# The last pass over the tokens beside the last eight pair blocks, with rows that finish the output themselves

## The chip, the core and the metric

The kernel runs on one core of a Trainium2 chip. The metric is the time of one execution in device microseconds (us); lower is better. TensorE (PE) multiplies, VectorE (DVE) and ScalarE (ACT) work on tiles of 128 partitions, GpSimd (POOL) adds a little and issues the indirect DMAs (gathers and scatters by a list of row numbers), and SyncE (SP) issues the plain DMAs. All DMAs share 16 DMA engines.

## The reference, cut to what matters

Two layers work on 4096 tokens of 256 floats (4 x 1024 x 256). Each layer adds `s * silu(ffn(xn))` to `x`, where `xn` is the normalized `x` and `s` the output of an attention-like part. The change touches the end of the second layer:

```
gate_scores = softmax(xn @ Wg + bg)                      # 8 experts
topk_scores, topk_idx = top_k(gate_scores, 2)            # two experts for each token
topk_scores = topk_scores / (sum(topk_scores) + 1e-08)
y_e   = gelu(xn @ W1[e] + b1[e]) @ W2[e] + b2[e]         # 256 -> 1024 -> 256
g     = silu(sum over the two chosen experts of topk_scores * y_e)
x     = x + s * g                                        # the output
```

So each token has two results, of its first and of its second choice; their weighted sum goes through silu, is multiplied by `s` and added to `x`.

## The kernel before

The work of every engine is written out by a plan: a list of steps in one order (`schedule0` for the first layer, `schedule1` for the second). Each engine walks the list and issues the steps that are its own, in that order, and semaphores hold them together. So the place of a step in the list sets what stands ahead of it on each engine, on SP's and POOL's DMA queues too.

In the second layer the 8192 token-expert pairs are sorted by expert into blocks: 32 pair blocks of 256 rows and 7 single blocks of 128 rows (for the remainders of the experts), 39 in all, the singles last. For block `n` the steps are:

- `load_rows1`: POOL gathers the block's rows of `xn` (128 rows for each DMA, tile `xg`), two blocks ahead. `load_weights`: SP loads the expert's weights (tile `WE`, 2180 KB, three buffers), three blocks ahead, once the second product that last used the buffer has been evacuated.
- `w1`: PE multiplies the transposed rows with W1 in eight pieces into three PSUM banks in turn, and ACT applies gelu to each piece (`hT`). `xg_turn`: PE transposes the rows of the next block, ACT copies them (`xgT`). `w2`: PE multiplies with W2 into bank 5, and DVE adds the bias and evacuates the bank (`y1`, six buffers). There is one bank 5, so `w2` of a block needs `y1` of the block before.
- `y1_out`: POOL puts the 128 rows of each tile where the list `result_of` says, into `result1` (row `t` for the first choice of token `t`, row 4096 + `t` for the second).

In the first 16 blocks the attention-like part runs beside them (`spectra`, `bind`, `magnitudes`, `inverse`). Spectra of chunks that were computed ahead are saved to DRAM and loaded again (tile `Z`); `inverse` stores `s` to DRAM.

After block 19 SP loads all of `x` and `s` again (`load_xs`: 16 loads of 512 KB). The step `last` is the last pass: SP waits until every put has landed, loads the two results of all tokens (`both`, eight quarters of 512 tokens, two loads of 512 KB each), and for each quarter ACT multiplies the first result with its weight (`weigh`), DVE adds the second times its weight (`mix`), ACT applies silu, DVE multiplies with `s` and adds `x`, and SP stores the quarter to `out`. A quarter is a tile of 128 partitions x 4 x 256.

## Time and profile before

| | |
|---|---|
| median of 3 runs | 1212.1 us (1210.1 to 1212.15) |
| the profiled execution | 1211.69 us |
| its span (first to last instruction) | 1209.6 us |
| PE busy | 1040.9 us, 86% |
| DVE busy | 641.2 us, 53% |
| ACT busy | 525.8 us, 43% |
| POOL busy | 367.2 us, 30% |
| DMA | 208.65 MB, mean 173 GB/s |

The busy times are sums over stages with different limits, so they don't tell what bounds the end of the kernel; that is read from the views of the trace by stage, from who waits for whom, and from the chain of work that ended last. The times of the views are microseconds from the start of the span.

### The profile page before, as it was taken

The numbers are of one execution on the slowest core, as the hardware profiler recorded it, in microseconds if no ns is written. First come the engines' busy times: TensorE is split into PE (matmuls) and PEld (weight loads), VectorE is DVE, ScalarE is ACT, GpSimd is POOL, SyncE is SP. The second block draws the span as 40 slices with busy tenths as digits, with TensorE's granted clock in tenths as the row PEclk, the third lists the DMA queues.
The fourth block names the chain that finished last, engine by engine and source line by source line (L and its number), as shares of the span: only waits on it lengthen the run. The fifth ranks groups of instructions, "written<-read, shape, count | busy, mean of one in ns | idle before, by whom it ended". The sixth has DMA issues, their size and how long they took to land.

```text
span 1209.6 us, 16520 instructions
## 1 busy us (share of the span) xinstructions
PE 1040.9 (86%) x6152; PEld 890.7 (74%) x6152; DVE 641.2 (53%) x1379; ACT 525.8 (43%) x1078; POOL 367.2 (30%) x352
## 2 busy tenths in 40 slices
PE   3463899999999993889799999999999999999940
PEld 3342778888888872578688788888888888888940
DVE  7562786776777766786787565647400000000018
ACT  4321465545545536631644554445222223332445
POOL 1055244545545450001333323223222222331200
PEclk9776999999999997987899999999999999999975
DMA  9912403444443427526266352525554984555948
GB/s 296 254 63 77 132 27 102 128 134 126 129 126 95 132 83 242 181 86 249 71 252 253 116 186 106 196 100 197 198 192 183 316 327 181 196 205 204 337 139 285
DMA packets 100911, 208.65 MB, mean 173 GB/s; under 512 B 9850, under 2 KB 86150, under 8 KB 95840
## 3 DMA queue, kind: packets, MB, share of 16 engines
q1 hardware_dynamic: 89264, 176.27, 42.2%
q0 software_dynamic: 11568, 31.34, 7.9%
q8 instruction: 49, 0.80, 0.3%
q14 instruction: 30, 0.25, 0.1%
HBM read 159.86 MB, written 49.75 MB: 173 GB/s over the span
## 4 chain that ended last, share of the span: by engine, by line
PE 67%; DVE 13%; DMA 6%; ACT 6%; SPq 3%; issue 3%; another core or an unknown queue 2%; POOL 0%; POOLq 0%; ACTq 0%; DVEq 0%
PE PS L1185 17%; PE PS L1175 16%; PE PS L1074 6%; PE PS L909 5%; PE PS L959 4%; PE PS L1013 3%; PE PS L968 2%; PE PS L1084 2%; PE PS L1040 2%; PE PS L1051 2%; PE PS L1026 2%; DMA Z<-z_dram 2%; SPq L2205 1%; DVE stats L1207 1%
## 5 line engine op out<-in xcount | busy, mean ns | idle before, releaser
L1175 PE MATMUL PS<-xgT,WE 128*128 128x256 f32 (+1 forms) x1248 | 259.3, 366 | 16.2 <-ACT xgT L1977 8.2
L1990 ACT ACTIVATE hT<-PS,WE 128x256 f32<-128x256 f32 (+1 forms) x312 | 140.1, 455 | 276.6 <-PE PS L1175 267.7
L1175 PEld LDWEIGHTS PS<-xgT,WE 128*128 128x128 f32 x1248 | 221.8, 193 | 46.9 <-ACT hT L1990 9.4
L1185 PE MATMUL PS<-WE,hT 128*128 128x256 f32 x1136 | 251.6, 379 | 0.0
L1185 PEld LDWEIGHTS PS<-WE,hT 128*128 128x128 f32 x1136 | 213.4, 190 | 27.7
L1730 DVE TENSOR_TENSOR y<-PS,WE 128x512 f32<-128x512 f32 (+1 forms) x39 | 25.1, 643 | 364.2 <-PE PS L1185 364.2
L2089 POOL DMA_INDIRECT result<-y,result_of x71 | 71.6, 1009 | 270.4 <-DVE y L1730 260.0
L2078 POOL DMA_INDIRECT xg<-xn_dram,token_of x71 | 73.3, 1033 | 140.8 <-DVE result_of L1646 119.5
L909 PE MATMUL PS<-XT,Wf 128*128 128x256 f32 x384 | 93.4, 401 | 0.0
L909 PEld LDWEIGHTS PS<-XT,Wf 128*128 128x128 f32 x384 | 76.2, 203 | 10.7
L2040 POOL TENSOR_TENSOR sc<-sc,sc_max 128x512 f32<-128x512 f32 x56 | 58.5, 1045 | 74.2 <-DVE sc_max L1368 73.9
L2047 POOL TENSOR_TENSOR prob<-prob,row_sum 128x512 f32<-128x512 f32 x56 | 58.6, 1046 | 60.5 <-DVE row_sum L1380 59.8
L1074 PE MATMUL PS<-rowsT,wgu 128*128 128x160 f32 x512 | 75.6, 301 | 0.0
L1074 PEld LDWEIGHTS PS<-rowsT,wgu 128*128 128x128 f32 x512 | 71.9, 190 | 2.3 <-issue 1.4
L2066 POOL TENSOR_TENSOR MAG<-SQ 128x768 f32<-128x768 f32 x16 | 29.1, 1820 | 129.8 <-ACT SQ L1959 129.8
L898 PE MATMUL PS<-const,XN 128*128 128x128 f32 x128 | 25.7, 330 | 45.9 <-DVE XN L1223 40.2
L959 PE MATMUL PS<-XT,qkv_w 128*128 128x256 f32 x256 | 65.2, 400 | 0.0
L1364 DVE TENSOR_TENSOR sc<-PS,rel 128x512 f32<-128x512 f32 x64 | 43.1, 674 | 36.1 <-remote 21.2
L1378 DVE TENSOR_REDUCE row_sum<-prob 128x8 f32<-128x512 f32 x64 | 43.6, 681 | 27.5 <-ACT prob L1860 20.6
L898 PEld LDWEIGHTS PS<-const,XN 128*128 128x128 f32 x128 | 17.0, 162 | 55.9 <-DVE XN L1223 24.5
L1870 ACT ACTIVATE PT<-PS 128x512 f32<-128x512 f32 x64 | 38.4, 600 | 37.9 <-PE PS L1026 31.0
L959 PEld LDWEIGHTS PS<-XT,qkv_w 128*128 128x128 f32 x256 | 48.7, 201 | 7.9 <-issue 0.4
(238 smaller groups left out, 1588.5 us busy)
## 6 DMA issues: line engine op xcount, KB each, us to landing
WE<-in_experts SPq DMA_DIRECT2D x39, 2180.0 KB
wgu<-in_w_gate SPq DMA_DIRECT2D x32, 256.0 KB, 2.8
wgu<-in_w_up SPq DMA_DIRECT2D x32, 256.0 KB, 3.1
wdn<-in_w_down SPq DMA_DIRECT2D x32, 256.0 KB
both<-result SPq DMA_DIRECT2D x16, 512.0 KB, 8.8
table<-zeros POOLq DMA_DIRECT2D x1, 5160.0 KB, 35.1
rows<-table SPq DMA_DIRECT2D x32, 129.0 KB
X<-in_x SPq DMA_DIRECT2D x8, 512.0 KB, 6.8
```

The source lines that it names most:

```text
L909: m = e.matmul(PS[:, u.bank, part * CH:(part + 1) * CH], Wf[:, n, k, part * P:(part + 1) * P], XT1[:, ch, k, :], start=k == 0, stop=k == K ...
L959: m = e.matmul(PS[:, u.bank, c * UT:(c + 1) * UT], qkv_w[:, k, col:col + P], XT0[:, unit, k, :], start=k == 0, stop=k == KD - 1)
L1074: m = e.matmul(PS[:, u.bank + f, n * CAP:(n + 1) * CAP], wgu0[:, ex % 2, n, k, f * P:(f + 1) * P], rowsT[:, grp % 2, k, j * CAP:(j + 1) * ...
L1175: m = e.matmul(PS[:, FIRST_H_BANK + nth % HR, 0:rows], W1[n % WR][:, k, c * P:(c + 1) * P], xgT[:, n % 2, k, 0:rows], start=k == 0, stop=k ...
L1185: m = e.matmul(PS[:, u.bank, j * D:(j + 1) * D], hT[:, n % 2, c, j * P:(j + 1) * P], W2[n % WR][:, c, :], start=c == 0, stop=c == KF - 1)
L1364: e.tensor_tensor(by_half(sc[:, r, :, :, :]), score_of(PS, s), by_half(rel[:, :, :, :]), ALU.add).then_inc(free[u.bank], 1)
L1378: e.tensor_reduce(row_sum[:, s % RR, :], prob[:, s % PR0, :, :], AX.X, ALU.add).then_inc(row_sum_done, 1)
L1990: e.activation(hT[:, n % 2, c, 0:rows], PS[:, FIRST_H_BANK + (KF * n + c) % HR, 0:rows], ACT.Gelu_apprx_tanh, bias=b1[n % WR][:, c:c + 1], ...
L2040: e.tensor_tensor(by_head, by_head, sc_max[:, s % SR, :].unsqueeze(2).to_broadcast([P, PAIRS, WIN]), ALU.subtract).then_inc(sc_sub_done, 1)
L2047: e.tensor_tensor(prob[:, s % PR0, :, :], prob[:, s % PR0, :, :], row_sum[:, s % RR, :].unsqueeze(2).to_broadcast([P, PAIRS, WIN]), ALU.mu ...
L2078: e.indirect_dma_start(out=xg[:, n % XR, j, :], out_offset=None, in_=xn_dram, in_offset=bass.IndirectOffsetOnAxis(ap=token_of[:, tile:tile ...
L2089: e.indirect_dma_start(out=result1, out_offset=bass.IndirectOffsetOnAxis(ap=result_of[:, tile:tile + 1], axis=0), in_=y1[:, n % YR, j, :], ...
```

## The change

The last pass no longer stands behind the blocks. The single blocks move between pair blocks (blocks 17, 19, ... 29), so that the last eight blocks, 31 to 38, are pair blocks (`EARLY` = 31, `LAST` = 38). The results of blocks 0 to 30 go to `result1` as before and a second time to `other1`, those of 31 to 37 to `other1` alone; both arrays are first filled with zeros, by SP, in 30 of the first layer's expert steps. Beside blocks 31 to 35 the old last pass runs over all tokens, in the quarters that `MIXED_AT` lists for each block (one or two), with `1 + tanh(z/2)` in place of silu: for a token with a row in a late block this output isn't yet right. Three buffers hold `both` and five hold `xs`, so later quarters are loaded as earlier ones are stored.

The 2048 rows of the late blocks finish their tokens themselves. For each row POOL gathers `x`, `s` and the two weights of its token (`late_rows`, tile `fin`) and the result of the token's other choice (`late_other`, from `other1`, once every put of the blocks ahead has landed). DVE scales that (`late_scale`), adds the block's own result times its weight (`late_sum`), ACT takes tanh (`late_gate`), DVE multiplies with `s` and adds `x` (`late_rest`), and POOL scatters the finished rows over `out` (`late_put`), after the stores of all quarters, each block's put after the put before has landed. A token whose two rows are both in late blocks is written twice, the right value last. `late_select` works out which row goes where. The last block's second product is split over banks 5 and 7, one tile each.

`x`, `s` and the weights now stand side by side in one array, `late_dram`, in rows of 514 floats; `weight1` is stored there once by SP, 8 bytes for each token. Some semaphores are merged. The core of the diff:

```diff
-SLOT_TILES = [2] * PAIR_SLOTS + [1] * SINGLE_SLOTS
-SLOT_AT = [sum(SLOT_TILES[:n]) for n in range(len(SLOT_TILES))]
+LATE, FIRST_SINGLE = 8, 17
+BLOCKS = [(2, 2 * n) for n in range(PAIR_SLOTS)]
+for n in range(SINGLE_SLOTS):
+    BLOCKS.insert(FIRST_SINGLE + 2 * n, (1, 2 * PAIR_SLOTS + n))
+SLOT_TILES, SLOT_AT = [tiles for tiles, _ in BLOCKS], [at for _, at in BLOCKS]
 NSLOT = len(SLOT_TILES)
+EARLY, LAST = NSLOT - LATE, NSLOT - 1
+LATE_AT, LATE_TILES = SLOT_AT[EARLY], 2 * LATE
...
-XS_AT = CHUNKS + 3
+XSR, BR = 5, 3
+XS_AT, LATE_ROWS_AT = CHUNKS + 1, CHUNKS + 4
+MIXED_AT = [[0], [1, 2], [3], [4, 5], [6, 7]]
+PUT_AT = {EARLY + 5: (0, 1), EARLY + 6: (2, 3, 4), EARLY + 7: (5, 6)}
...
-        add("w2", n)
+        if n > EARLY:
+            add("late_gate", n - 1)
+            add("late_rest", n - 1)
+        for q in MIXED_AT[n - EARLY] if EARLY <= n < EARLY + len(MIXED_AT) else ():
+            add("weigh", q)
+            add("mix", q)
+        for q in MIXED_AT[n - EARLY] if EARLY <= n < EARLY + len(MIXED_AT) else ():
+            add("gate1", q)
+            add("store", q)
+        for m in PUT_AT.get(n, ()):
+            add("late_put", EARLY + m)
+        if n >= EARLY:
+            add("late_scale", n)
+        if n < LAST:
+            add("w2", n)
+        else:
+            for j in range(2):
+                add("w2_last", j)
...
-        add("y1_out", n)
+        if n < LAST:
+            add("y1_out", n)
+        if EARLY <= n + 1 < NSLOT:
+            add("late_other", n + 1)
+        if EARLY <= n < LAST:
+            add("late_sum", n)
         if n + WR < NSLOT:
             add("load_weights", n + WR)
-        if n == XS_AT:
-            add("load_xs")
+        if XS_AT <= n < XS_AT + XSR:
+            add("load_xs", n - XS_AT)
+        if n + 1 == EARLY:
+            for q in range(BR):
+                add("load_both", q)
+        if n >= LATE_ROWS_AT:
+            for i in range(2):
+                if 2 * (n - LATE_ROWS_AT) + i < LATE_TILES:
+                    add("late_rows", 2 * (n - LATE_ROWS_AT) + i)
+        if n + 2 == EARLY:
+            add("late_select")
...
+        def late_sum(n, j):
+            i = n - EARLY
+            tile = 2 * i + j
+            u = use["w2_last", j] if n == LAST else use["w2", n]
+            w.wait_ge(free[u.bank], u.emptied)
+            w.wait_ge(late_step, late_n.n)
+            e.scalar_tensor_tensor(out=other[:, i % 2, j, :], in0=y1[:, n % YR, j, :], scalar=own_weight[:, tile:tile + 1],
+                                   in1=other[:, i % 2, j, :], op0=ALU.mult, op1=ALU.add).then_inc(late_summed, 1)
+
+        def late_rest(n, some):
+            i = n - EARLY
+            tiles = slice(2 * i + some.start, 2 * i + some.stop)
+            z, gate = other[:, i % 2, some, :], gate_late[:, i % 2, some, :]
+            w.wait_ge(late_gated, tiles.stop)
+            e.scalar_tensor_tensor(out=z, in0=gate, scalar=1.0, in1=z, op0=ALU.add, op1=ALU.mult).then_inc(
+                late_step, late_n.step())
+            w.wait_ge(late_step, late_n.n)
+            e.scalar_tensor_tensor(out=z, in0=z, scalar=0.5, in1=fin[:, tiles, D:2 * D], op0=ALU.mult, op1=ALU.mult).then_inc(
+                late_step, late_n.step())
+            w.wait_ge(late_step, late_n.n)
+            m = e.tensor_tensor(fin[:, tiles, 0:D], fin[:, tiles, 0:D], z, ALU.add)
+            m.then_inc(late_ready, tiles.stop - tiles.start)
...
+            elif what == "late_scale":
+                n, = at
+                i = n - EARLY
+                w.wait_ge(other_in[i % 2], 32 * (i // 2 + 1))
+                for j in range(2):
+                    tile = 2 * i + j
+                    e.tensor_scalar(other[:, i % 2, j, :], other[:, i % 2, j, :], other_weight[:, tile:tile + 1], None,
+                                    ALU.mult).then_inc(late_step, late_n.step())
...
+            elif what == "w2_last":
+                j, = at
+                u = use["w2_last", j]
+                filled_by(u)
+                w.wait_ge(weights_in[LAST % WR], weights1_landed(LAST))
+                w.wait_ge(y_out[LAST % YR], y1_landed(LAST % YR, LAST))
+                e.tensor_tensor(y1[:, LAST % YR, j, :], PS[:, u.bank, 0:D], b2[LAST % WR], ALU.add).then_inc(free[u.bank], 1)
+                w.wait_ge(free[u.bank], u.emptied)
+                late_sum(LAST, j)
+                late_rest(LAST, slice(j, j + 1))
...
+                x_four, s_four = xs[q % XSR][:, 0, :, :], xs[q % XSR][:, 1, :, :]
+                w.wait_ge(gated1, q + 1)
+                w.wait_ge(x_in[q % XSR], 32 + 32 * (q // XSR + 1))
+                e.scalar_tensor_tensor(out=first, in0=second, scalar=1.0, in1=first, op0=ALU.add, op1=ALU.mult).then_inc(
+                    scaled1, 1)
+                w.wait_ge(scaled1, 2 * q + 1)
+                e.scalar_tensor_tensor(out=first, in0=first, scalar=0.5, in1=s_four, op0=ALU.mult, op1=ALU.mult).then_inc(
+                    scaled1, 1)
+                w.wait_ge(scaled1, 2 * q + 2)
+                e.tensor_tensor(x_four, x_four, first, ALU.add).then_inc(out_ready, 1)
...
+        def late_put(n, j):
+            tile = 2 * (n - EARLY) + j
+            w.wait_ge(late_ready, tile + 1 if n == LAST else tile - j + 2)
+            wait_stored(w, QUARTERS)
+            if n > EARLY:
+                w.wait_ge(late_stored, 32 * (n - EARLY))
+            e.indirect_dma_start(
+                out=out, out_offset=bass.IndirectOffsetOnAxis(ap=put_of[:, tile:tile + 1], axis=0), in_=fin[:, tile, 0:D],
+                in_offset=None, bounds_check=T - 1, oob_is_err=False).then_inc(late_stored, 16)
...
+                w.wait_ge(results_zeroed, 16 * 2 * (E0 - 2))
                 for j in range(SLOT_TILES[n]):
                     tile = SLOT_AT[n] + j
+                    for results in (result1, other1) if n < EARLY else (other1,):
+                        e.indirect_dma_start(
+                            out=results, out_offset=bass.IndirectOffsetOnAxis(ap=result_of[:, tile:tile + 1], axis=0),
+                            in_=y1[:, n % YR, j, :], in_offset=None, bounds_check=TOPK * T - 1,
+                            oob_is_err=False).then_inc(y_out[n % YR], 16)
...
+            elif what == "late_other":
+                n, = at
+                i = n - EARLY
+                wait_results1(w, n)
+                w.wait_ge(selected, 1)
+                if i >= 2:
+                    w.wait_ge(late_ready, 2 * (i - 1))
+                for j in range(2):
+                    tile = 2 * i + j
                     e.indirect_dma_start(
-                        out=result1, out_offset=bass.IndirectOffsetOnAxis(ap=result_of[:, tile:tile + 1], axis=0),
-                        in_=y1[:, n % YR, j, :], in_offset=None, bounds_check=TOPK * T - 1,
-                        oob_is_err=False).then_inc(y1_out[n % YR], 16)
+                        out=other[:, i % 2, j, :], out_offset=None, in_=other1,
+                        in_offset=bass.IndirectOffsetOnAxis(ap=other_of[:, tile:tile + 1], axis=0),
+                        bounds_check=TOPK * T - 1, oob_is_err=False).then_inc(other_in[i % 2], 16)
...
+        def zero_results(ex):
+            rows = TOPK * T // (E0 - 2) // P * P
+            first = rows * (ex - 2)
+            rows = rows if ex + 1 < E0 else TOPK * T - first
+            w.wait_ge(filled, 4)
+            for results in (result1, other1):
+                e.dma_start(results[first:first + rows, :].rearrange("(r p) d -> p r d", p=P),
+                            zeros[:, 0:D].unsqueeze(1).to_broadcast([P, rows // P, D])).then_inc(results_zeroed, 16)
...
+        def load_both(q):
+            wait_results1(w, EARLY)
+            if q >= BR:
+                w.wait_ge(out_ready, q - BR + 1)
+            for k in range(TOPK):
+                e.dma_start(both[q % BR][:, k, :, :], result_view[:, k, 4 * q:4 * q + 4, :]).then_inc(both_in[q % BR], 16)
...
+            elif what == "store":
+                q, = at
+                w.wait_ge(out_ready, q + 1)
+                e.dma_start(out_view[:, 4 * q:4 * q + 4, :], xs[q % XSR][:, 0, :, :]).then_inc(stored[q % XSR], 16)
+                if q + BR < QUARTERS:
+                    load_both(q + BR)
+                if q and q - 1 + XSR < QUARTERS:
+                    load_xs(q - 1 + XSR)
```

Three places show how the rows of the engines stand now. On DVE, before, the evacuations of the blocks (`y_163<-PS,WE`) follow each other with nothing between them, and the last pass stands behind the last single block:

```order
L1730 TENSOR_TENSOR y_163<-PS,WE 128x512 x16
L1730 TENSOR_TENSOR y_163<-PS,WE 128x256 x7
L1738 SCALAR_TENSOR_TENSOR both_172<-both_172,weight_55 128x256 x4
L1738 SCALAR_TENSOR_TENSOR both_173<-both_173,weight_55 128x256 x4
L1749 TENSOR_TENSOR both_172<-both_172,xs_164 128x1024
L1751 TENSOR_TENSOR xs_164<-xs_164,both_172 128x1024
```

On DVE, now, in block 32 (a block with two quarters, `both_181` and `both_182`), between the late rest of block 31 and the evacuation of block 32:

```order
L1569 SCALAR_TENSOR_TENSOR other<-other,fin 128x512
L1572 TENSOR_TENSOR fin<-fin,other 128x2x256
L1897 SCALAR_TENSOR_TENSOR both_181<-both_181,weight_55 128x256 x4
L1897 SCALAR_TENSOR_TENSOR both_182<-both_182,weight_55 128x256 x4
L1906 SCALAR_TENSOR_TENSOR both_181<-both_181 128x1024
L1909 SCALAR_TENSOR_TENSOR both_181<-both_181,xs_176 128x1024
L1912 TENSOR_TENSOR xs_176<-xs_176,both_181 128x1024
L1906 SCALAR_TENSOR_TENSOR both_182<-both_182 128x1024
L1909 SCALAR_TENSOR_TENSOR both_182<-both_182,xs_177 128x1024
L1912 TENSOR_TENSOR xs_177<-xs_177,both_182 128x1024
L1872 TENSOR_SCALAR other<-other,other_weight 128x256 x2
L1835 TENSOR_TENSOR y_173<-PS,WE 128x512
```

The mixes, the two stores' three operations each and the late scale now stand ahead of the evacuation that frees bank 5.

On SP, before, the end of the weight loads and the first loads of the last pass:

```order
L2231 DMA WE<-in_experts 128x4360
L2243 DMA both_172<-result 128x4x256 x2
L2243 DMA both_173<-result 128x4x256 x2
L2243 DMA both_174<-result 128x4x256 x2
L2243 DMA both_175<-result 128x4x256 x2
```

On SP, now, in block 32: the stores of quarters 1 and 2, what is loaded behind each, and the weights of block 35:

```order
L2475 DMA out<-xs_176 128x4x256
L2439 DMA both_181<-result 128x4x256 x2
L2431 DMA xs_175<-late_dram 128x4x256
L2432 DMA xs_175<-late_dram 128x4x256
L2475 DMA out<-xs_177 128x4x256
L2439 DMA both_182<-result 128x4x256 x2
L2431 DMA xs_176<-late_dram 128x4x256
L2432 DMA xs_176<-late_dram 128x4x256
L2462 TENSOR_LOAD slot_expert
L2462 ISA x2
L2463 ISA
L2463 DMA WE<-in_experts 128x4360
```

Stores, results and `xs` of the quarters now stand ahead of a block's weights in the same queue.

On POOL, before, the end of the program: one put and one row load for each single block, and three puts:

```order
L2078 DMA xg<-xn_dram,token_of 128x256
L2089 DMA result<-y_163,result_of 8192x256
L2078 DMA xg<-xn_dram,token_of 128x256
L2089 DMA result<-y_163,result_of 8192x256
L2078 DMA xg<-xn_dram,token_of 128x256
L2089 DMA result<-y_163,result_of 8192x256 x3
```

On POOL, now, from the put of block 35 to the end (`y_173` into `other` is `y1_out`, `other<-other` is `late_other`, `out<-fin` is `late_put`):

```order
L2270 DMA other<-y_173,result_of 8192x256 x2
L2293 DMA other<-other,other_of 128x256 x2
L2257 DMA xg<-xn_dram,token_of 128x256 x2
L2236 DMA out<-fin,put_of 4096x256 x4
L2270 DMA other<-y_173,result_of 8192x256 x2
L2293 DMA other<-other,other_of 128x256 x2
L2236 DMA out<-fin,put_of 4096x256 x6
L2270 DMA other<-y_173,result_of 8192x256 x2
L2293 DMA other<-other,other_of 128x256 x2
L2236 DMA out<-fin,put_of 4096x256 x6
```

Thirty indirect DMAs stand in this row, sixteen of them scatters into `out`.

## Rows read from the trace of the kernel before

**Rows 1.** The page: the span.

```profile
span 1209.6 us, 16520 instructions
```

**Rows 2.** Busy time by engine, second experts; columns: stretch, length, engines, PEclk, DMA, GB/s.

```profile
690.00:1163.00 473.00, 469.57 (x2375) 415.54 (x2373) 125.52 (x240) 181.13 (x377) 129.24 (x122) 1.00 0.55 201
```

**Rows 3.** What TensorE waited for, 690 to 1165 us: total, times, longest.

```profile
PE PS L1175 <- DMA WE<-in_experts: 1.8, 1, 1.8
...
PE PS L1161 <- DMA xg<-xn_dram,token_of: 0.5, 1, 0.5
```

**Rows 4.** The chain of waits in order of time: start, us, what.

```profile
621.46 11.26 DMA Z<-z_dram
...
1082.98 6.91 PE PS L1175 x32
...
1090.32 6.91 PE PS L1185 x32
...
1115.35 7.21 DMA xg<-xn_dram,token_of
...
1159.43 3.47 PE PS L1185 x16
...
1164.13 2.07 DMA result<-y,result_of
...
1166.32 0.38 SPq L2243
```

**Rows 5.** Timeline of one pair block: start, us, engine, line, operation [idle before <-releaser].

```profile
1011.34 6.88 PEld L1175 LDWEIGHTS PS<-xgT,WE 128*128 128x128 f32 x32
...
1011.75 0.69 DVE L1730 TENSOR_TENSOR y<-PS,WE 128x512 f32<-128x512 f32 x1 [13.56 <-PE PS L1185]
...
1013.24 1.01 POOL L2089 DMA_INDIRECT result<-y,result_of  x1 [9.28 <-DVE y L1730]
...
1014.56 1.00 POOL L2089 DMA_INDIRECT result<-y,result_of  x1 [0.30 <-issue]
...
1019.10 0.60 ACT L1977 ACTIVATE xgT<-PS 128x512 f32<-128x512 f32 x1
```

**Rows 6.** Busy time in four stretches, columns as in rows 2.

```profile
1014.00:1022.00 8.00, 8.00 (x41) 7.05 (x40) 0.00 (x0) 3.41 (x7) 3.31 (x4) 1.00 0.92 344
...
945.00:970.00 25.00, 25.00 (x122) 22.01 (x121) 1.38 (x2) 6.81 (x14) 5.34 (x6) 1.00 1.07 360
975.00:990.00 15.00, 13.16 (x62) 11.24 (x61) 0.69 (x1) 3.32 (x7) 4.06 (x4) 1.00 1.02 425
...
1171.00:1191.00 20.00, 0.00 (x0) 0.00 (x0) 16.74 (x28) 15.59 (x31) 0.00 (x0) 0.50 1.09 348
```

**Rows 7.** Timeline from the last put to the first quarter, columns as in rows 5.

```profile
1164.13 0.97 POOL L2089 DMA_INDIRECT result<-y,result_of  x1 [6.06 <-DVE y L1730]
...
1171.80 1.70 ACT L2000 ACTIVATE both<-both,weight 128x256 f32<-128x256 f32 x4 [10.44 <-DMA both<-result]
1172.34 1.68 DVE L1738 SCALAR_TENSOR_TENSOR both<-both,weight 128x256 f32<-128x256 f32 x4 [8.98 <-ACT both L2000]
...
1176.41 1.04 ACT L2009 ACTIVATE both<-both 128x1024 f32<-128x1024 f32 x1
```

**Rows 8.** Groups of DVE by shape: busy us, mean ns | idle before.

```profile
L1679 DVE TENSOR_TENSOR PR<-Z 128x512 f32<-128x512 f32 x16 | 11.1, 691 | 0.6
...
L1751 DVE TENSOR_TENSOR xs<-xs,both 128x1024 f32<-128x1024 f32 x8 | 9.8, 1225 | 0.3
```

**Rows 9.** POOL's indirect DMAs by line: duration ns min/median/max, first and last start.

```profile
L2089 POOL DMA_INDIRECT result<-y,result_of x71: 966/997/1156, 605.6 to 1164.1; - x71
...
L2078 POOL DMA_INDIRECT xg<-xn_dram,token_of x71: 998/1035/1333, 569.5 to 1143.5; - x71
```

**Rows 10.** Busy time ahead of the second experts, columns as in rows 2.

```profile
580.00:582.00 2.00, 0.00 (x0) 0.00 (x0) 0.41 (x1) 1.99 (x3) 1.49 (x1) 0.52 0.00 0
...
590.00:592.00 2.00, 2.00 (x10) 1.71 (x10) 1.93 (x6) 0.98 (x3) 0.00 (x0) 0.92 0.00 0
```

268 lines of the change are left out of this document (178 added, 90 removed).

## The prediction

> **What bounds the kernel now.** I read the page first. Its span is 1209.6 us [rows 1], and the profiled execution took 1211.69 us, so 2.1 us lie outside the span; the median of the runs is 1212.1, 0.4 above the execution that I sum against. The busy time of each engine by stretch comes next: over the second experts (690 to 1163 us) TensorE is busy for 469.6 of 473 us, VectorE for 125.5, ScalarE for 181.1 [rows 2]. What TensorE waits for there comes to 2.3 us from DMAs [rows 3]. So these blocks are bound by TensorE, and the others have room. The chain of waits gives a pair block: first product 6.91, second product 6.91, 14.25 from start to start [rows 4], so 0.43 for the transposes between them. The last matmul ends at 1162.90 (1159.43 + 3.47). From there to the end of the span are 46.7 us without a matmul: the last pass. That is all that the change can win, apart from the 2.3.
>
> **What goes.** The 46.7 us. The 1.8 us wait for weights stands right behind the 16 loads of `xs` issued in one go, now spread over five blocks; the 0.5 for rows stands in the seven single blocks in a row, now apart. I count all 2.3 as gone (price if not: 2.3). The last matmul would then end at 1160.6. Eight late blocks are 8 x 14.25 - 0.43 (the last transposes nothing) = 113.6 us, so block 31 starts at 1047.0. I count from there as t.
>
> **What is added ahead of t = 0.** Zeros for two result arrays go out in the first layer (60 stores), each row of blocks 0 to 30 is put twice, `xs`, the late rows and the weights of the choices move. POOL was busy for 129 of 473 us, DMA for 0.55 of the time [rows 2]: that hides them, and without the cover each more put is 1.3 us of POOL [rows 5]. The zeros are 16.8 MB, at 348 GB/s 48 us of DMA time in 30 pieces of 1.6; a piece delays the loads behind it by that much, which the experts' two buffers hide, and without them each piece is a wait. One place has no cover: in the second layer's first blocks the chain goes through reloaded spectra, which land 11.26 us after their issue behind a block's weights [rows 4]. Two more puts are 0.26 MB, at 344 GB/s [rows 6] 0.75 us, at most three times: 0 to 2.3, I take 1.5.
>
> **The late blocks, VectorE's side.** Durations: weighing a quarter 1.70, its mix ends 0.5 later and takes 1.68, the gate 1.05 [rows 7]; a 128x1024 operation 1.22, so a store's three are 3.7; a 512-wide 0.69, so a late rest's three 2.1 [rows 8]; a scale of two 256-wide 0.8, as half a mix; the evacuation `y1` 0.69 [rows 5]; late sum 0.85 and late gate 1.0 as twice a mix and a weighing piece. ScalarE comes to the late gate 8.0 us into a block, behind the eight gelus and the copy of the transposes (1011.34 to 1019.70 in [rows 5]). The second product of block n + 1 may start 7.35 us into it, but needs `y1` of n, and VectorE reaches that only behind late rest, mixes, stores and scale.
>
> Block 31: `y1` of 30 ends at 0.75. The weights of 33 and four puts are 2.75 MB, as much as the 8 us behind the like point moved [rows 5, 6], so they have landed at 10.1. Only then does SP load the first quarters; the first is weighed 5.5 us after its issue (1166.32 to 1171.80 [rows 4, 7]), at 15.6. It is mixed at 17.8, gated at 18.9, stored at 22.6, block 31's other rows are scaled at 23.4, and `y1` starts there and ends at 24.1. The second product of 32 was due at 14.25 + 7.35 = 21.6: late by 2.5. The gelus of 32 stand behind the gate on ScalarE too; its first product stops after three of its eight pieces and is late by the same 2.5, not by more. Block 33 starts at 28.5 + 2.5 = 31.0.
> In the later blocks a chain repeats: late gate (1.0) behind the late sum or the 8.0 us, late rest (2.1), each mix (1.7), each store (3.7), scale (0.8), `y1` (0.7). The weighing hides beside the rest.
> Block 32, two quarters, from 14.25: late sum 24.95, gate 25.95, rest 28.05, mixes to 31.4, stores to 38.8, scale 39.6, `y1` 40.3, due 31.0 + 7.35 = 38.35: late by 1.95, and block 34 starts at 47.2.
> Block 33, one quarter: late sum 41.15, gate 42.15, rest 44.25, mix 45.95, gated 47.0, store 50.7, `y1` 52.2, due 54.55: no wait. Block 35 starts at 61.45.
> Block 34, two: gate not before 47.2 + 8.0 + 1.0 = 56.2, rest 58.3, mixes 61.65, stores 69.05, `y1` 70.55, due 68.8: late by 1.75. Block 36 starts at 77.45.
> Block 35, two: late sum 71.4, gate 72.4, rest 74.5, mixes 77.85, stores 85.25, `y1` 86.75, due 84.8: late by 1.95, if the eighth quarter is there when ScalarE comes to it at 74.1.
>
> **The late blocks, DMA's side.** SP issues in order. At 348 GB/s [rows 6] a quarter's results or its `xs` (1.05 MB) take 3.0, its output 1.5; a block's weights (2.23 MB) with POOL's six transfers (0.79 MB) take 8.4 at 360. From 11.3 on: three quarters to 20.3; idle until the first output at 23.8, with quarter 3 to 28.3; weights 34 to 36.7; output 1, quarter 4, `xs` 5 to 44.2; output 2, quarter 5, `xs` 6 to 51.7; weights 35 to 60.1 (needed at 61.45); output 3, quarter 6, `xs` 7 to 67.6; weights 36 to 76.0 (needed at 77.45); output 4 and quarter 7 to 80.5, seen at 81.4. That is 7.3 after 74.1. Mix 7 then ends at 83.6, both stores at 91.0, scale 91.8, `y1` of 35 at 92.5: late by 7.7 in place of 1.95. The range of this term is 1.95 (queue at 425 GB/s, its best stretch [rows 6], weights come sooner) to some 10.
> Behind ScalarE's wait for the quarter stand the gelus of 36, so that its first product stops too, inside the same 7.7. Behind POOL's wait for put n stand the row loads of n + 3: for 36 they are issued by 66.7 and land by 67.8, due 68.4. If they meet the weights of 36, they are late by some 4; that moves the second product of 35 (2.8), not `y1` of 35, which the quarter sets.
> Together TensorE waits 2.5 + 1.95 + 1.75 + 7.7 = 13.9; its last matmul ends at t = 127.5.
>
> **The end: POOL's queue.** That is not the end of the kernel. From `y1` of 35 on POOL issues 15 pairs of indirect DMAs in order: put 35, gather for 36, rows 38, late puts 31 and 32, put 36, gather for 37, late puts 33 to 35, put 37, gather for 38, late puts 36 to 38. Eight of them wait until an earlier put has landed. No gather or put here had that wait, so it is bounded: a put landed 1.1 us after its issue ended (2.07 less 0.97 [rows 4, 7]) with no other transfer; a gather beside a weight load took 7.21 with its issue of 1.04, 6.2 after it [rows 4, 9]. After `y1` of 35 only one weight load and small transfers are left, so I take 1.1, and 0.75 from the semaphore to POOL's start (0.8 in [rows 5]), less the 0.3 gap: 1.55 each. For put 35, which meets weights 38, I add 3.4 (0 to 5.1). Sum: 0.8 + 30 x 1.3 + 8 x 1.55 + 3.4 + last landing and end 1.4 = 57.0. It starts at 92.5 and ends at 149.5; VectorE's and TensorE's work of block 38 fits inside it.
> The span: 1047.0 + 149.5 + 1.5 = 1198.0; with 2.1 around it 1200.1. **I predict 1200 us**, 12 less than now: of 46.7 + 2.3, 13.9 go back to TensorE's waits, 22 to POOL's queue after the last matmul.
>
> **A rule against it.** POOL's DMA instructions took 0.97 to 1.33 us in all 142 cases of the second layer, with VectorE busy beside many of them [rows 9]. The Trainium skill, "SBUF — State Buffer" (the box on DVE blocking DMA), says that GpSimd can't write its descriptors while VectorE runs an operation that takes the shared port, with 620 ns grown to 3100 ns; the late scales are of that kind. By that page each of the 30 instructions would be 2.5 us longer if all met one, an estimate of 1275 us in all.
>
> **Rivals.**
> - The cover holds: quarter 7 is there in time, puts land at once, the spectra aren't delayed. `y1` of 35 at 86.75, the queue 53.6: 1047.0 + 86.75 + 53.6 + 2.1 = 1189. For: the queue ran at 425 GB/s in one stretch; against: 360 in the stretch most like it.
> - The clock falls: ahead of the second experts TensorE stood still at 580 to 582 us with the granted clock at 0.52, the lower of its levels of 1.2 and 2.4 GHz, and had 0.92 only at 590 to 592 [rows 10]. If some six of these us had matmuls, such a stop costs 3 us more, an estimate. The longest stop reckoned here is 5 us (block 36). Two of them, and weights or rows late in one more block (2 to 5): 1206 to 1214, hardly a gain.
> - Slower: each landing that POOL waits for takes 6.2 us, as beside a weight load. Nine of them are 46 more: 1246. It decides from 1.3 us more for each (2.4 in place of 1.1). Against: no weights move then.
> - POOL's instructions stretch beside VectorE, the rule above: from 0.4 us on each it is no gain. [rows 9] leave it little.
>
> **How the numbers follow.** The sum as made, 1193 to 1208: 0.55. Cover holds, 1182 to 1193: 0.25; below that, 0.03, if POOL's waits are shorter than 1.55. Clock and late weights: 0.10, half of it still a gain. Slower by landings: 0.05, by stretched instructions: 0.02. A change under 0.2% (2.4 us) can't be told from none. Faster 0.88, same 0.05, slower 0.07. The range 1182 to 1211 leaves out the two ends.
>
> **What would show it.** TensorE's waits in the last eight blocks: 2 to 3 us in 32 and 33 and 35, the longest in 36, on gelu and `y1`. The last matmul near 1176 of the span, with 20 us of POOL's puts behind it. ScalarE's longest wait in block 35 for `both`. If the last matmul stands more than 30 us before the end, POOL's landings are dearer; if less than 12, its waits are cheaper; if TensorE doesn't wait at all, VectorE's queue was mis-sized.

## The result, and the profile after

The change makes the kernel slower: the median of nine runs is 1266.72 us (1255.18 to 1269.83), that of ten runs of before 1213.91 (1210.10 to 1219.17); the ratio is 1.0427, with a 95% interval of 1.0397 to 1.0456. The prediction of 1200 us, with a range of 1182 to 1211, missed. The profiled execution of after took 1267.65 us, against the 1211.69 of before.

The page of after, its span, its busy times and its DMA packets, against [rows 1]:

```profile
span 1265.9 us, 16916 instructions
...
PE 1065.5 (84%) x6152; PEld 903.6 (71%) x6152; DVE 681.5 (54%) x1460; ACT 529.1 (42%) x1092; POOL 477.6 (38%) x453
...
DMA packets 127731, 239.99 MB, mean 190 GB/s; under 512 B 16750, under 2 KB 109436, under 8 KB 122656
```

TensorE runs as many matmuls as before (6152) and is recorded busy for 24.6 us more (1065.5 against 1040.9), at a lower granted clock (0.97 and 0.93 in the next view, 1.00 before [rows 2]). The view is the busy time by stretch, with the columns of [rows 2]: the second experts up to block 31, the late blocks 31 to 38, and what lies behind the last matmul.

```profile
690.00:1089.00 399.00, 377.04 (x1874) 328.29 (x1874) 121.49 (x245) 148.14 (x311) 161.89 (x153) 0.97 0.59 210
1089.00:1237.00 148.00, 121.76 (x539) 103.94 (x537) 71.14 (x113) 59.92 (x125) 58.75 (x51) 0.93 0.70 241
1237.00:1266.00 29.00, 0.00 (x0) 0.00 (x0) 4.96 (x12) 0.83 (x2) 10.85 (x11) 0.56 0.16 53
```

The first matmul of block 31 starts at 1088.55, and the last matmul of all ends at 1236.4. Against the span of 1198.0 that the prediction summed up, the 67.9 us that are too many lie in three places:

| | forecast | measured | more |
|---|---|---|---|
| block 31 starts (with the 1.5 for `Z`) | 1048.5 | 1088.55 | 40.0 |
| its start to the last matmul's end | 127.5 | 147.9 | 20.4 |
| last matmul to the end | 22.0 | 29.5 | 7.5 |

So the largest miss is not in the late blocks, at which nearly all of the working was aimed, but ahead of them. In the first row of the fence TensorE is idle for 22.0 of 399 us, where before it was idle for 3.4 of 473 [rows 2].

**Ahead of the late blocks: ScalarE learns late that a bank is full.** What TensorE waited for between 880 and 1090 us (total, times, longest):

```profile
PE PS L1246 <- ACT hT L2158: 10.6, 7, 3.2
PE PS L1232 <- issue: 5.5, 1, 5.5
PE PS L1246 <- issue: 5.1, 6, 1.3
```

`w1` (L1246) waits for gelu (L2158), as if ScalarE were slow. Two timelines of the same 14 us in block 24 show that it isn't. TensorE, with the columns of [rows 5]:

```profile
984.52 4.63 PE L1246 MATMUL PS<-xgT,WE 128*128 128x256 f32 x20
990.17 1.13 PE L1246 MATMUL PS<-xgT,WE 128*128 128x256 f32 x4 [1.01 <-issue]
992.99 1.13 PE L1246 MATMUL PS<-xgT,WE 128*128 128x256 f32 x4 [1.69 <-ACT hT L2158]
995.14 2.08 PE L1246 MATMUL PS<-xgT,WE 128*128 128x256 f32 x4 [1.02 <-issue]
```

ScalarE:

```profile
985.67 0.47 ACT L2158 ACTIVATE hT<-PS,WE 128x256 f32<-128x256 f32 x1 [3.51 <-PE PS L1246]
987.50 0.47 ACT L2158 ACTIVATE hT<-PS,WE 128x256 f32<-128x256 f32 x1 [1.35 <-PE PS L1246]
989.64 0.47 ACT L2158 ACTIVATE hT<-PS,WE 128x256 f32<-128x256 f32 x1 [1.67 <-PE PS L1246]
992.46 0.47 ACT L2158 ACTIVATE hT<-PS,WE 128x256 f32<-128x256 f32 x1 [2.35 <-PE PS L1246]
994.61 0.47 ACT L2158 ACTIVATE hT<-PS,WE 128x256 f32<-128x256 f32 x1 [1.68 <-PE PS L1246]
996.74 0.47 ACT L2158 ACTIVATE hT<-PS,WE 128x256 f32<-128x256 f32 x1 [1.65 <-remote]
997.48 0.84 ACT L2158 ACTIVATE hT<-PS,WE 128x256 f32<-128x256 f32 x2 [0.27 <-PE PS L1246]
```

The product has eight eighths of four matmuls; without a stall a gelu starts each 0.86 us. TensorE ran the first 20 matmuls, five eighths, by 989.15 and then stood. The gelu of the fourth eighth started at 992.46, some 4 us after its matmuls had ended by the record, and ScalarE was idle for 2.35 us ahead of it, waiting for TensorE. At the end the backlog comes all at once, three gelus in 1.6 us, faster than TensorE can make such pieces. So the matmuls were done, and the news of them came late; with three banks for the product (HR = 3) TensorE then has to stop. The trace's record of the semaphore agrees: its increment for the fourth eighth is recorded at 992.44, 4.3 us behind the recorded end of the matmuls (988.14) and 0.02 ahead of the gelu. The other way the news is prompt: the fourth gelu ends at 992.93, and TensorE goes on at 992.99.

In the same time POOL is in a row of 13 indirect DMAs; its first and last rows:

```profile
978.75 1.01 POOL L2270 DMA_INDIRECT result<-y,result_of  x1 [13.64 <-DVE y L1835]
...
994.44 1.00 POOL L2257 DMA_INDIRECT xg<-xn_dram,token_of  x1 [0.30 <-issue]
```

The pattern holds for the trace: in blocks 6 to 16, 31 and 33 to 38 nearly all eighths come 0.86 us apart, or closer. In the pair blocks behind a single (18, 20, ... 30) POOL has the doubled puts of a pair and of a single, the rows and mostly the late rows behind one another, and there many of the eighths are 1.4 to 4.3 us apart. In blocks 22 to 30 the lateness begins 6.8 to 7.7 us into a row of ten to thirteen DMAs without a pause, at its sixth; the rows of up to six in blocks 6 to 16 show none.

**In the late blocks: rows.** What TensorE waited for from 1088 to 1245 us:

```profile
PE PS L1232 <- DMA xg<-xn_dram,token_of: 20.3, 5, 8.0
PE PS L1246 <- ACT hT L2158: 4.1, 1, 4.1
```

Its transposes (L1232) wait for the rows that POOL gathers. POOL's timeline shows why these are late:

```profile
1114.94 1.00 POOL L2270 DMA_INDIRECT other<-y,result_of  x1 [8.78 <-DVE y L1835]
1116.25 0.99 POOL L2270 DMA_INDIRECT other<-y,result_of  x1 [0.31 <-issue]
1126.47 1.79 POOL L2293 DMA_INDIRECT other<-other,other_of  x1 [9.23 <-DMA other<-y,result_of]
1128.56 2.06 POOL L2293 DMA_INDIRECT other<-other,other_of  x1 [0.30 <-issue]
1130.92 1.00 POOL L2257 DMA_INDIRECT xg<-xn_dram,token_of  x1 [0.30 <-issue]
```

The gather of the other rows (L2293) waits 9.23 us until the put ahead has landed, beside weights, `xs` and quarters; the rows of a later block stand behind it in POOL's queue.

**Behind the last matmul.** POOL's puts and gathers, where each second pair waits for a landing:

```profile
1235.87 0.97 POOL L2236 DMA_INDIRECT out<-fin,put_of  x1 [2.23 <-DMA out<-fin,put_of]
...
1242.92 1.04 POOL L2293 DMA_INDIRECT other<-other,other_of  x1 [2.23 <-DMA other<-y,result_of]
...
1257.04 0.97 POOL L2236 DMA_INDIRECT out<-fin,put_of  x1 [0.30 <-issue]
```

The last put is issued by 1258.0, and the span ends 7.9 us later. The trace has only POOL's closing drain there, a sequencer instruction of 6.12 us. Before had one too, of 5.36 us, but behind the last put of results, beside the last pass.

### The profile page after: what moved, and what is told of

Same layout as the page of the kernel before. It is cut to its first block, busy times and chain, and to the rows that moved or that the text cites. A ratio compares the mean times of both kernels' runs of the same rounds, so it can differ in the third digit from the quotient of the medians.

```text
span 1265.9 us, 16916 instructions
## 1 busy us (share of the span) xinstructions
PE 1065.5 (84%) x6152; PEld 903.6 (71%) x6152; DVE 681.5 (54%) x1460; ACT 529.1 (42%) x1092; POOL 477.6 (38%) x453
## 4 chain that ended last, share of the span: by engine, by line
PE 60%; DVE 12%; DMA 9%; issue 7%; ACT 6%; POOL 2%; another core or an unknown queue 2%; SPq 1%; POOLq 0%; ACTq 0%; DVEq 0%
PE PS L1246 14%; PE PS L1256 14%; PE PS L1145 5%; PE PS L980 5%; PE PS L1030 4%; DMA other<-y,result_of 3%; PE PS L1084 2%; PE PS L1111 2%; PE PS L1155 2%; PE PS L1039 2%; PE PS L1097 2%; DMA Z<-z_dram 2%; PE PS L1122 2%; DVE stats L1287 1%
## 5 line engine op out<-in xcount | busy, mean ns | idle before, releaser
L1246 PE MATMUL PS<-xgT,WE 128*128 128x256 f32 (+1 forms) x1248 | 271.7, 375 | 32.0 <-ACT hT L2158 22.6
L1246 PEld LDWEIGHTS PS<-xgT,WE 128*128 128x128 f32 x1248 | 225.8, 197 | 70.2 <-ACT hT L2158 29.4
L2158 ACT ACTIVATE hT<-PS,WE 128x256 f32<-128x256 f32 (+1 forms) x312 | 139.1, 455 | 269.6 <-PE PS L1246 235.5
L2257 POOL DMA_INDIRECT xg<-xn_dram,token_of x71 | 76.9, 1084 | 141.1 <-DVE result_of L1751 119.9
L2270 POOL DMA_INDIRECT result<-y,result_of x55 | 54.8, 997 | 162.2 <-DVE y L1835 152.8
L2270 POOL DMA_INDIRECT other<-y,result_of x69 | 68.9, 998 | 45.7 <-DVE y L1835 23.7
L2226 POOL DMA_INDIRECT mixed_dram<-y,row_token x40 | 39.7, 994 | 47.4 <-DVE y L1514 43.0
```

The costliest lines, as they stand in the source:

```text
L1246: m = e.matmul(PS[:, FIRST_H_BANK + nth % HR, 0:rows], W1[n % WR][:, k, c * P:(c + 1) * P], xgT[:, n % 2, k, 0:rows], start=k == 0, stop=k ...
L2158: e.activation(hT[:, n % 2, c, 0:rows], PS[:, FIRST_H_BANK + (KF * n + c) % HR, 0:rows], ACT.Gelu_apprx_tanh, bias=b1[n % WR][:, c:c + 1], ...
L2257: e.indirect_dma_start(out=xg[:, n % XR, j, :], out_offset=None, in_=xn_dram, in_offset=bass.IndirectOffsetOnAxis(ap=token_of[:, tile:tile ...
L2270: e.indirect_dma_start(out=results, out_offset=bass.IndirectOffsetOnAxis(ap=result_of[:, tile:tile + 1], axis=0), in_=y1[:, n % YR, j, :], ...
```

## The experiments

The theory after the result: rows of indirect DMAs on POOL make the news of TensorE's pieces late (some 35 us), POOL's wait for landings holds up the rows (some 20), the rest is at the end. The rivals were the order of the blocks (singles among pairs), the zeros, and the weight loads. Every ratio is to runs of before on the same chip; the medians of before lie between 1211.7 and 1214.0 us, so kernels that ran on different chips can be set against each other to within some 2 us.

**The order of the blocks alone**, in the kernel before:

```diff
-SLOT_TILES = [2] * PAIR_SLOTS + [1] * SINGLE_SLOTS
+BLOCKS = [(2, 2 * n) for n in range(PAIR_SLOTS)]
+for n in range(SINGLE_SLOTS):
+    BLOCKS.insert(17 + 2 * n, (1, 2 * PAIR_SLOTS + n))
```

> The kernel before, with nothing changed but the order of the blocks: the seven single blocks stand between pair blocks (17, 19, ... 29) as in the changed kernel. In the changed kernel the first products of the pair blocks that follow a single one take up to 13 us in place of 6.9, because ScalarE is told of them up to 6 us late, and block 31 starts some 35 us later than forecast. First theory (POOL's run of 9 to 13 indirect DMAs in a row beside two weight loads does it, the order alone does not; here a run has 6): pair blocks stay at 14.25 us, 1210 to 1220 us in all. Rival (the order itself does it, by two weight loads 7 us apart): the same slow first products and 1235 to 1250 us.

1222.36 us (1221.72 to 1223.23), ratio 1.0079 (1.0051 to 1.0107). All gelus of the pair blocks come 0.86 us apart. TensorE has one wait of 7.0 us, for weights, that before had not. So the order costs some 8 us in the kernel before, 2 more than I had expected, and doesn't make the lateness. In the next kernel, which has this order and loads `xs` spread over the blocks, that wait isn't there.

**The early rows put once**, all else as in the changed kernel:

```diff
-                    for results in (result1, other1) if n < EARLY else (other1,):
+                    for results in (result1,) if n < EARLY else (other1,):
```

> The changed kernel, with each row of blocks 0 to 30 put once, into the first result array only (the second array then holds only zeros and late rows, so late outputs lack the other expert's share; the work after it is the same). POOL's run in a pair of single and pair block falls from 9 or 13 DMAs to 6 or 10. First theory (the length of POOL's run beside the weight loads): blocks 18, 20 and 30 come back to 0.86 us for each eighth of a first product, blocks 22 to 28 are slow for a shorter time; 10 to 25 us faster than the changed kernel, 1242 to 1257 us. Rival (the order of the blocks, or the gathered late rows alone): within 4 us of 1267.

1226.02 us (1224.57 to 1229.44), ratio 1.0120 (1.0088 to 1.0153): 40.7 us below the changed kernel, more than I had expected. Busy times up to block 31, which now starts at 1051.09:

```profile
690.00:1052.00 362.00, 361.21 (x1863) 321.01 (x1863) 121.93 (x245) 146.87 (x307) 117.94 (x110) 1.00 0.60 218
```

TensorE works for 361.21 of 362 us at the full granted clock; from 880 to 1052 us it has no wait. The second puts cost 37.5 us ahead of block 31 (1088.55 less 1051.09), with 44 us more of POOL's busy time (161.89 less 117.94) that I had counted as hidden. From the first product of block 17 to that of block 31 it is 185.36 us in the changed kernel and 150.73 here: 21.2 us more of an idle TensorE and 13.5 us of slower matmuls. Some of the lateness is left; the gelus of block 22:

```profile
954.56 0.47 ACT L2158 ACTIVATE hT<-PS,WE 128x256 f32<-128x256 f32 x1 [0.27 <-PE PS L1246]
955.34 0.47 ACT L2158 ACTIVATE hT<-PS,WE 128x256 f32<-128x256 f32 x1 [0.31 <-PE PS L1246]
956.76 0.47 ACT L2158 ACTIVATE hT<-PS,WE 128x256 f32<-128x256 f32 x1 [0.95 <-PE PS L1246]
958.20 0.47 ACT L2158 ACTIVATE hT<-PS,WE 128x256 f32<-128x256 f32 x1 [0.97 <-PE PS L1246]
```

They are up to 1.4 us apart near the end of the row of DMAs, but three banks cover that.

**The singles in a row**, blocks 24 to 30, the late rows from block 17 on:

```diff
-LATE, FIRST_SINGLE = 8, 17
+LATE, FIRST_SINGLE = 8, 24
-    BLOCKS.insert(FIRST_SINGLE + 2 * n, (1, 2 * PAIR_SLOTS + n))
+    BLOCKS.insert(FIRST_SINGLE + n, (1, 2 * PAIR_SLOTS + n))
-XS_AT, LATE_ROWS_AT = CHUNKS + 1, CHUNKS + 4
+XS_AT, LATE_ROWS_AT = CHUNKS + 1, CHUNKS + 1
```

> The changed kernel, with the seven single blocks in one row (24 to 30) ahead of the late blocks and the late rows gathered three blocks sooner, beside pair blocks 17 to 23 and one single. First theory: no run of POOL is long enough beside a pair block's first product; the pair blocks take 14.25 us, the single ones 7.25 to 8.5; 20 to 35 us faster, 1232 to 1247 us. Rival (the number of puts and gathers as such, wherever they stand): as slow, 1260 to 1270 us, with the waits in other blocks.

1238.33 us (1232.12 to 1245.98), ratio 1.0195 (1.0147 to 1.0243). The same number of puts, but a pair's row of DMAs has a whole pair block to itself: the pairs 17 to 23 run at 0.86. Of the singles block 25 has late eighths (1.4 to 2.9 us apart in place of 0.45). The waits for rows in the late blocks stay (19.3 us, five times).

**The rows ahead of the gathers that wait**, so that POOL loads rows first:

```diff
+        if EARLY <= n:
+            add("late_other", n)
...
-        if EARLY <= n + 1 < NSLOT:
-            add("late_other", n + 1)
```

> The changed kernel, with POOL's row loads of block n+2 issued ahead of the gather of the other rows for block n, not behind it, so that they no longer stand behind the wait for the landing of the puts. TensorE waits 20.3 us for rows in the late blocks. Theory: the rows come 6 to 10 us sooner and nearly all of that wait goes; 12 to 20 us faster, 1247 to 1255 us. Rival (rows are late since POOL's transfers stand behind full hardware queues, in whatever order they are issued): the wait shrinks by a third at most, 1258 to 1267 us, or it comes back as a wait for the other rows on VectorE.

1258.93 us (1255.11 to 1262.06), ratio 1.0385 (1.0345 to 1.0425), only 8 less than the changed kernel, which is what the rival said. TensorE's wait in the late blocks has a new name:

```profile
PE PS L1256 <- DVE y L1835: 14.6, 3, 6.8
```

VectorE's timeline says what is ahead of the evacuation `y1`: the late scale, which waits for the gather that now comes later.

```profile
1130.36 0.62 DVE L1872 TENSOR_SCALAR other<-other,other_weight 128x256 f32<-128x256 f32 x2 [5.57 <-DMA other<-other,other_of]
```

The landing's price is only moved from POOL's queue to VectorE's. It goes away only if nothing urgent stands behind either wait.

**The early puts in two groups**, from block 16 on, the second put of a block after the last gelu of the next:

```diff
+        if apart(n - 1):
+            add("y1_other", n - 1)
...
+            elif what == "y1_other":
+                n, = at
+                w.wait_ge(h_full, KF * (n + 2))
```

> The changed kernel with as many puts and gathers as it has, but POOL issues them in two groups in blocks 16 to 29: first the puts into the first result array and the row loads, then, once ScalarE can be told that the first product of the next block is done, the puts into the second array and the gathers of late rows. The kernel with one put showed 1226 us with 55 fewer puts. Theory (what makes ScalarE late is the run of indirect DMAs in flight beside a first product, not their number): 0.86 us for each eighth of a first product everywhere in blocks 17 to 30, block 31 at about 1052 us, 1225 to 1238 us in all. Rival (the number and bytes of the puts as such): 1250 us or more.

1242.65 us (1239.97 to 1245.89), ratio 1.0250 (1.0212 to 1.0288), 5 us above what I expected. Block 31 starts at 1063.44 in place of 1088.55; around the singles up to ten DMAs still follow one another, and there is still some lateness (waits for gelu of 5.6 us in all). The waits for rows in the late blocks stay at 18.2.

**The late work one block later**: the edits of the two kernels ahead of this, and beside them the scale, sum, gate and rest of a late block stand a block later, with the late puts of block 31, 32 and 34 in the gaps of POOL:

```diff
+PUT_AHEAD = {EARLY + 5: (0,), EARLY + 6: (1,), EARLY + 7: (3,)}
+PUT_AT = {EARLY + 6: (2,), EARLY + 7: (4, 5, 6)}
...
+        if n > EARLY:
+            add("late_scale", n - 1)
+            add("late_sum", n - 1)
...
+        if n > EARLY:
+            add("late_gate", n - 1)
...
+            if n > EARLY:
+                add("late_rest", n - 1)
```

> The split puts, and the late stage in another order: row loads ahead of the gathers on POOL, the late rows of block n finished by VectorE one block later (behind the next block's mixes, the last three operations behind its y1), and the late puts one by one between other DMAs of POOL. Theory (in the late blocks TensorE waits for POOL's and VectorE's order, since each stood behind a landing that it need not wait for): the waits for rows and y1 in blocks 31 to 38 fall from over 30 us to under 10, the last matmul comes at about 1175 to 1185 and the end some 20 us behind it, 1195 to 1212 us. Rival (the late blocks are bound by what the DMA queues carry, 338 GB/s and a busy share of 0.96 in the worst 40 us): 1215 to 1230 us.

1220.92 us (1216.79 to 1225.67), ratio 1.0067 (1.0040 to 1.0094): the time that the rival gave. The waits for rows and for `y1` in the late blocks are gone. What is left there:

```profile
PE PS L1259 <- ACT hT L2171: 11.8, 3, 6.7
PE PS L1259 <- DMA WE<-in_experts: 1.7, 1, 1.7
```

The gelus stand behind ScalarE's weighing of quarters that have not come yet, 6.7 us for the eighth quarter. This is the DMA bound that the prediction had worked out for block 35 (7.7). Busy times from 1064 to 1152 us, in blocks 31 to 36:

```profile
1064.00:1152.00 88.00, 75.75 (x346) 65.11 (x345) 51.80 (x82) 45.16 (x94) 35.84 (x32) 0.95 0.96 340
```

The 16 DMA engines are at 0.96 and 340 GB/s over 88 us.

**The zeros alone**, 60 stores of zeros into two spare arrays in the first layer of the kernel before:

```diff
+            for results in (spare0, spare1):
+                e.dma_start(results[first:first + rows, :].rearrange("(r p) d -> p r d", p=P),
+                            zeros[:, 0:D].unsqueeze(1).to_broadcast([P, rows // P, D])).then_inc(results_zeroed, 16)
```

> The kernel before, with the 60 stores of zeros (16.8 MB) of the changed kernel into two arrays that nothing reads, waited for ahead of the first put of the second layer (and three small weight loads told by one semaphore). In the changed kernel the second layer starts some 5 us later; two waits of 1.4 us for rows of the first experts are new there. Theory (the stores delay loads of the first layer): 3 to 6 us slower than before, 1216 to 1220 us. Rival (hidden, as forecast; the 5 us come from somewhere else): 1212 to 1215 us.

1214.47 us (1212.77 to 1220.50, ten runs), ratio 1.0019 (1.0002 to 1.0036): some 2.3 us (0.2 to 4.4). They are nearly hidden, as the prediction had it, and cost less than the 3 to 6 that I had expected here.

**Singles ahead of the last early pairs**, blocks 17 to 23, the late rows from block 23 and `xs` from 24, with the pipeline of the late work:

```diff
-    BLOCKS.insert(FIRST_SINGLE + 2 * n, (1, 2 * PAIR_SLOTS + n))
+    BLOCKS.insert(FIRST_SINGLE + n, (1, 2 * PAIR_SLOTS + n))
...
-XS_AT, LATE_ROWS_AT = CHUNKS + 1, CHUNKS + 4
+XS_AT, LATE_ROWS_AT = CHUNKS + 8, CHUNKS + 7
...
```

> The late order of e6, but the puts in one group again, the seven single blocks in one row as blocks 17 to 23, the late rows gathered beside blocks 23 to 30 and xs loaded beside 24 to 28. In e6 first products of the pair blocks 18 to 30 still lost some 11 us, where POOL's run after a single block reached into them. Theory (in a row of pair blocks a run begins with the block and its fifth DMA comes after 6 us, when the first product is all but done): 0.86 or 0.45 us for each eighth of a first product in blocks 17 to 30, block 31 some 11 us sooner, 1205 to 1214 us. Rival (a run of eight DMAs in each of blocks 24 to 30 makes ScalarE late as before): 1218 to 1230 us.

1216.45 us (1209.62 to 1227.01, ten runs), ratio 1.0047 (1.0014 to 1.0080). Blocks 25 to 30 run at 0.86 with all puts doubled; 18 and 24 are still late. Block 31 starts at 1057.95, 3.3 us sooner than in the pipelined kernel in place of some 11, and the time is 2 us above what I had expected.

**The quarters one block later too**, beside the edit ahead of this:

```diff
-MIXED_AT = [[0], [1, 2], [3], [4, 5], [6, 7]]
+MIXED_AT = [[], [0, 1], [2], [3, 4], [5, 6], [7]]
```

> As e8, with the quarters of the last pass one block later: none in block 31, then two, one, two, two and one in blocks 32 to 36; the late puts start one block later. In e6 TensorE waited 5 us in block 32 for the first quarter and 8 us in block 36 for the eighth, which came late through full queues (0.87 to 1.09 busy for 60 us). Theory (these two waits are the quarters' and go when the quarters have a block more): 6 to 12 us sooner last matmul than in e8, but a longer queue of late puts behind it, 1198 to 1210 us and below e8. Rival (the bytes bound the stage wherever the quarters stand, and POOL's queue at the end takes back what is left): within 4 us of e8 or slower.

1211.23 us (1202.75 to 1214.94, ten runs), ratio 0.9978 (0.9952 to 1.0004): not to be told from before, and 5 us below the kernel ahead of it, as expected, but a little above the 1198 to 1210. Its profile settles three rivals. The gelus of its last block:

```profile
1179.83 0.47 ACT L2164 ACTIVATE hT<-PS,WE 128x256 f32<-128x256 f32 x1 [3.01 <-remote]
1182.67 0.47 ACT L2164 ACTIVATE hT<-PS,WE 128x256 f32<-128x256 f32 x1 [2.37 <-PE PS L1252]
1186.21 0.47 ACT L2164 ACTIVATE hT<-PS,WE 128x256 f32<-128x256 f32 x1 [3.06 <-PE PS L1252]
```

They are 2.8 to 3.5 us apart with no weights being loaded. POOL issues eighteen indirect DMAs with no pause beside them; the first and the last of this row, the DMA behind it, and the busy times of the stretch:

```profile
1164.14 1.00 POOL L2299 DMA_INDIRECT other<-other,other_of  x1 [5.00 <-DMA other<-y,result_of]
...
1186.45 0.99 POOL L2242 DMA_INDIRECT out<-fin,put_of  x1 [0.30 <-issue]
1189.67 0.97 POOL L2242 DMA_INDIRECT out<-fin,put_of  x1 [2.23 <-DMA out<-fin,put_of]
```

```profile
1164.00:1192.00 28.00, 21.02 (x79) 15.79 (x78) 5.58 (x12) 6.03 (x14) 19.41 (x20) 0.80 0.28 92
```

So weight loads aren't what makes the news late, and neither are full DMA engines: they are at 0.28. Nor is it many DMAs under way at once: the last put has landed 2.23 us after its issue, as in the quiet tail, so with a new DMA each 1.3 us two or three are under way. VectorE is told late too, not only ScalarE: in the kernel ahead of this a second product ends at 1175.33, and its evacuation starts at 1177.13, 1.8 us later.

**One array in place of two.** Early rows are put once. The two halves of one array hold the results of early and of late blocks, and `late_select` gives each late row the half in which its token's other result lies. A late put whose token has a later late row is skipped by its index, so the late puts need no order. The rows go ahead of the gathers, the late work and the quarters are a block later, the singles stay as in the changed kernel:

```diff
-    result1, other1 = dram("result1", (TOPK * T, D)), dram("other1", (TOPK * T, D))
+    results1 = dram("results1", (2 * TOPK * T, D))
+    result1, other1 = results1[0:TOPK * T, :], results1[TOPK * T:, :]
...
-MIXED_AT = [[0], [1, 2], [3], [4, 5], [6, 7]]
-PUT_AT = {EARLY + 5: (0, 1), EARLY + 6: (2, 3, 4), EARLY + 7: (5, 6)}
+MIXED_AT = [[], [0, 1], [2], [3, 4], [5], [6, 7]]
+PUT_AT = {EARLY + 6: (0, 1, 2), EARLY + 7: (3, 4, 5, 6)}
...
-            if n > EARLY:
-                w.wait_ge(late_stored, 32 * (n - EARLY))
...
+                e.scalar_tensor_tensor(out=other_f[:, :], in0=other_late[:, :], scalar=float(TOPK * T), in1=other_f[:, :],
+                                       op0=ALU.mult, op1=ALU.add).then_inc(route, step.step())
+                e.scalar_tensor_tensor(out=token_f[:, :], in0=other_later[:, :], scalar=float(T), in1=token_f[:, :],
+                                       op0=ALU.mult, op1=ALU.add).then_inc(route, step.step())
```

> A version that keeps the idea and takes out what the runs showed to cost time: one array of results whose second half takes the late rows, so that rows of blocks 0 to 30 are put once; the slot of each choice kept beside a token's weights, from which the gather's and the late put's rows follow exactly (a token whose other block is later is skipped, so late puts need no order among themselves); row loads ahead of the gathers; the late rows finished a block later; the quarters of the last pass in blocks 32 to 36; the late puts only once the first product of blocks 37 and 38 is done. Theory: block 31 at about 1052 us as with one put, 4 to 10 us of waits in the late blocks, the last matmul at 1168 to 1176, then four late puts, the last put, its landing and POOL's closing drain of 6 us, 13 to 18 us: 1183 to 1196 us. Rival (the DMA queues bound the late blocks, or POOL's runs beside the last first products make ScalarE late again): 1200 to 1212 us.

1190.44 us (1189.29 to 1197.15), ratio 0.9831 (0.9807 to 0.9856): 1.7% faster than before, as expected. Its busy times up to block 31, in the late blocks and behind them (its span is 1190.6 us):

```profile
690.00:1052.00 362.00, 361.20 (x1863) 320.87 (x1862) 123.61 (x264) 147.61 (x308) 117.82 (x110) 1.00 0.59 218
1052.00:1170.00 118.00, 114.94 (x539) 100.36 (x537) 70.60 (x113) 59.77 (x125) 56.11 (x50) 0.99 0.83 301
1170.00:1191.00 21.00, 0.00 (x0) 0.00 (x0) 4.93 (x12) 0.83 (x2) 10.08 (x10) 0.59 0.19 65
```

The late blocks take 118 us in place of 148, at a granted clock of 0.99, and TensorE has one wait in all the second half of the second experts:

```profile
PE PS L1259 <- DMA WE<-in_experts: 3.0, 1, 3.0
```

So the idea does save time, some 20 us, once POOL is relieved and the late blocks have another order: 46.7 us of last pass go, 20.7 come back behind the last matmul. These changes came together, so the run doesn't say what each is worth. It has one more row on the lateness: ten of POOL's DMAs follow one another from 1151.50 to 1165.15 beside the first product of block 38, and its gelus (1157.07 to 1163.04) come 0.86 us apart all the same. Some rows of these late puts are skipped. So the length of a row alone doesn't set the lateness either.

**The changed kernel with pauses**: the same DMAs, but POOL waits in blocks 17 to 29 until the first puts have landed, and again until the second have.

```diff
+                    if 17 <= n < EARLY - 1:
+                        landed = 16 * SLOT_TILES[n] * (1 if results is result1 else 2)
+                        w.wait_ge(y_out[n % YR], y1_landed(n % YR, n) + landed)
```

> The changed kernel, with POOL waiting in blocks 17 to 29 until a block's puts into the first array have landed before it issues those into the second, and until these have landed before it goes on to late rows and row loads: as many DMAs, but never more than some five of POOL's in flight. Theory (ScalarE is told late when POOL has more than four or five indirect DMAs in flight behind the weights): the eighths of the first products come back to 0.86 us, or at most one or two of a block are late; POOL's longer turn (13 DMAs and up to four landings in 21.5 us) may make the rows of the next block late instead, so 1225 to 1265 us in all. Rival (ScalarE is late while POOL is at indirect DMAs at all, however few are in flight): eighths of 1.4 to 2.9 us in blocks 18 to 30 as before.

1308.62 us (1308.32 and 1308.92), ratio 1.0809 (1.0731 to 1.0887). The time is outside what I expected, the gelus are what the theory says. Block 24 of this kernel:

```profile
1001.21 0.47 ACT L2158 ACTIVATE hT<-PS,WE 128x256 f32<-128x256 f32 x1 [0.31 <-PE PS L1246]
1002.07 0.47 ACT L2158 ACTIVATE hT<-PS,WE 128x256 f32<-128x256 f32 x1 [0.39 <-PE PS L1246]
1002.93 0.47 ACT L2158 ACTIVATE hT<-PS,WE 128x256 f32<-128x256 f32 x1 [0.39 <-PE PS L1246]
```

In all blocks from 18 to 30 the eighths come 0.86 us apart (0.45 in singles, but for the last two of block 19, 0.67 and 0.75). The number of DMAs is the same, so it isn't their number as such. What they cost now is plain waiting: TensorE, from 880 to 1110 us,

```profile
PE PS L1232 <- DMA xg<-xn_dram,token_of: 52.8, 6, 11.8
```

and POOL:

```profile
POOL other L2270 <- DMA result<-y,result_of: 72.0, 12, 8.7
```

A put takes up to 8.7 us to land here, as in the late blocks. The rows of two blocks ahead stand behind it.

## Why the prediction was wrong, point by point

- **"POOL was busy for 129 of 473 us, DMA for 0.55 of the time: that hides them."** This is the step that failed. The busy shares were right, and they were no bound: POOL had room, and so had the queue. What they don't show is what a row of indirect DMAs does to the other engines. The doubled puts made rows of ten to thirteen without a pause beside blocks 22 to 30, and there TensorE's news came up to some 6 us late. Putting once takes 40.7 us off the changed kernel; 37.5 of them lie ahead of block 31. Before never had more than four in a row, so its trace had no row on it. I did give a price for the case without cover, "1.3 us of POOL", but no rival in which the cover fails though POOL has time.
- **The zeros** were hidden but for 2.3 us (0.2 to 4.4). The 1.5 us for the spectra `Z` fit: the two landings in the chain of waits, 11.26 and 10.63 us before, are 11.40 and 11.96 (11.65 and 10.47 with rows put once). The 2.3 us of waits that were counted as gone did go: with rows put once TensorE has no wait from 880 to 1052 us. Block 31 starts there 2.6 us late (1051.09 against 1048.5); how that splits isn't settled.
- **The late blocks, 13.9 us of waits for `y1` and the eighth quarter.** TensorE's late blocks took 34.3 us more than their 113.6 without a wait: 25.7 idle, and the rest is slower matmuls (122.2 us busy, at a granted clock of 0.93). Most of the wait is for rows, 20.3 us in five places. The step "for 36 they are issued by 66.7 and land by 67.8" took a landing of 1.1 us for POOL's wait in all blocks but one; beside weights and quarters POOL waited 5.5 to 9.2 for the gathers of blocks 31 to 36. I had the right row, 6.2 us for a gather beside a weight load [rows 4, 9], and used it for put 35 only in part.
- **VectorE's and DMA's sums** could hardly be seen in the changed kernel, where the rows come first; block 32's wait for gelu is there, 4.1 us where 2.5 was forecast. With the rows out of the way the pipelined kernel shows the eighth quarter's wait at 6.7 us (forecast 7.7), on a queue at 340 GB/s (348 taken). That kernel finishes the late rows a block later than the forecast had them, so that the two numbers are so near is in part luck.
- **POOL's waits of "1.55 each".** In the tail POOL stands 2.22 to 2.28 us where nothing else moves, which is some 1.95 without the 0.3 us gap, 0.4 more than forecast. The Trainium skill, "DMA: Bandwidth & Descriptors" (Anatomy of one DMA — SWDGE (gpsimd) path), puts the fixed part of such a DMA at about 2.0 us, most of it the receipt of the write; the tail's rows agree with that, and the 9.23 beside weights shows how far it can go beyond. The larger part is the end: from the last put's issue to the end of the span it is 7.9 us, with the closing drain of 6.12 in it, and the sum had 1.4. That is 6.5 of the 7.5 us by which the tail was too short.
- **The rival "Slower: each landing that POOL waits for takes 6.2 us"** was given 0.05. Of the landings that it priced one came out so, 7.34 us for the gather of block 36, where its argument against ("no weights move then") does not hold; those of the tail did not. The dear ones stand ahead of them, at the gathers of blocks 31 to 35. So the time of 1246 that it gave, nearer to the measured one than mine, is luck.
- **The rival "The clock falls"** was priced at 3 us for a stop. From the first product of block 17 to that of block 31 TensorE is busy for 164.19 us, where the kernel with single puts needs 150.73 for the same blocks: 13.5 us by the clock, at a granted 0.94 against 1.00. The late blocks have 8.6 more. So of the 67.9 us about 22 are not waits but matmuls at a lower granted clock behind the waits.
- **The rule against it**, the Trainium skill's "SBUF — State Buffer" (the box on DVE blocking DMA), did not come true for the late scales: the six of POOL's DMA instructions that met one took 0.99 to 1.00 us. Seven that met VectorE's 128x1024 operations took 1.79 to 2.06 us. That is about 1 us more for each and not the 2.5 that the page's figures give, 7 us of POOL's time in all.

## What to carry to other kernels

An engine's busy share says that it can take more instructions, not what a long row of them does to the engines beside it: a change that doubles the DMAs of a queue needs its own bound for a row of them, and an experiment on that row alone. When a consumer waits for a producer whose work the trace shows done, look at what else is being issued at that time. And before a dependent gather is put into a queue, look at what stands behind it: in these kernels its landing cost 2.2 us on a quiet chip and 5 to 9 beside weight loads, whichever engine was made to wait.

## What the runs showed of the hardware

- While POOL issued nine to eighteen indirect DMAs with no pause, ScalarE was told of finished pieces of TensorE late, by up to some 6 us in the changed kernel; the gelus of a product came 1.4 to 4.3 us apart in place of 0.86. In blocks 22 to 30 it began 6.8 to 7.7 us into the row. It came without a weight load too, with the DMA engines at 0.28 and two or three DMAs under way, and was gone when POOL waited for landings in between. One row of ten did without it. Why stays open: what it is in POOL's issuing that holds the news up, no run here tells.
- POOL's closing drain after a kernel's last indirect DMAs took 5.36 us in before, 6.12 in after and 5.71 in the kernel with one array. In before other work ran beside it; in the other two nothing was left to run.
